# A graph network's first layer end: self term and bias summed by TensorE, all norms before the feature copies, and the last columns of head 0's row broadcast by TensorE

## What was changed

The self term and the bias go into the banks: for each tile TensorE adds an identity product of z + b0 * root, where root is the square root of the degree (`add_loop`), so that the scaling out of the bank does scale and ReLU in one instruction. VectorE norms and scales all four groups and copies the features out afterwards; the features get a second pair of banks. TensorE runs ten filler matmuls before the first transpose (`keep_busy`) and orders the groups anew. Head 0's row is stored and loaded in three pieces; its last quarter is broadcast over the partitions by two TensorE products with 128 equal weight columns (`last_columns`), which ScalarE copies from the banks. The work buffer, the row buffers and the order of the stores move with this. Declarations, the wait counts of the row loads and the copy of the equal columns are left out of the diff below.

```diff
--- before.py
+++ after.py
@@ -146,10 +146,10 @@
         z_res = aux[:, T * F:T * F + 2 * F].rearrange("p (a f) -> p a f", f=F)
         z_part = aux[:, T * F + 2 * F:T * F + 5 * F].bitcast(BF16).rearrange("p (u q f) -> p u q f", u=2, q=3)
         x1 = big[:, N:N + T * F].rearrange("p (t f) -> p t f", f=F)
-        work = big[:, 0:T * F].rearrange("p (t f) -> p t f", f=F)
-        x1_b = work
+        work = big[:, N + T * F:2 * N].rearrange("p (t f) -> p t f", f=F)
+        x1_b = big[:, 0:T * F].rearrange("p (t f) -> p t f", f=F)
         x1_tr = big[:, 2 * N:2 * N + TP * P]
-        s_rows = big[0:2 * H, 2 * N + TP * P:2 * N + 2 * TP * P].rearrange("p (b c) -> p b c", c=4 * P)
+        s_rows = [part[0:2 * H, 4 * P * m:4 * P * (m + 1)] for part in (low_part[7], big[:, 2 * N + 3 * N // 4:3 * N]) for m in range(2)]
         s_row = [big[:, 0:N], big[:, N:2 * N]]
         mask = [big[:, 2 * N + N // 4 * r:2 * N + N // 4 * (r + 1)] for r in range(4)] + [mask_4[:, :]]
...
+        w_head0 = early[:, 2 * F + 2 * FN + 2 * H:2 * F + 2 * FN + 2 * H + 2 * P].rearrange("p (e m) -> p e m", e=2)
         w2_d = low_part[8][:, 0:K * 2 * F].rearrange("p (k o) -> p k o", k=K)
         fold = low_part[8][:, K * 2 * F:K * 2 * F + 2 * F].rearrange("p (m f) -> p m f", m=2)
...
@@ -446,9 +446,9 @@
                 chain.do(nc.gpsimd.tensor_tensor(z_res[:, 1:2, :], z_res[:, 0:1, :], z_part[:, u, 1:2, :], ALU.subtract))
                 nc.gpsimd.tensor_copy(z_part[:, u, 2:3, :], z_res[:, 1:2, :]).then_inc(z_ready, 1)
-                chain.do(nc.gpsimd.tensor_tensor(xw[:, t, :], xw[:, t, :], d, ALU.mult))
-                chain.do(nc.gpsimd.tensor_tensor(xw[:, t, :], xw[:, t, :], b0_b[:, :].unsqueeze(1), ALU.add))
-            pool.sem_inc(zb_ready, 1)
+                r = root[:, t].unsqueeze(2).to_broadcast([P, 1, F])
+                chain.do(nc.gpsimd.tensor_tensor(z_res[:, 0:1, :], b0_b[:, :].unsqueeze(1), r, ALU.mult))
+                nc.gpsimd.tensor_tensor(xw[:, t, :], xw[:, t, :], z_res[:, 0:1, :], ALU.add).then_inc(loop_ready, 1)
             pool.wait_ge(nmax_part, 1)
             nc.gpsimd.partition_all_reduce(nmax[:, 1, :], nmax[:, 0, :], P, RMAX).then_inc(nmax_ready, 1)
...
@@ -522,30 +522,53 @@
             def evacuate(b):
                 for t in range(8 * b, 8 * b + 8):
-                    nc.scalar.activation(work[:, t, :], bank[b][:, t % 8 * F:(t % 8 + 1) * F], ACT.Copy, scale=dinv[:, t:t + 1])\
+                    nc.scalar.activation(work[:, t, :], bank[b][:, t % 8 * F:(t % 8 + 1) * F], ACT.Relu, scale=dinv[:, t:t + 1])\
                         .then_inc(l0_evacuated, 1)
             act.wait_ge(stage_read_dve, T)
             act.wait_ge(dinv_ready, T)
-            for b in range(GROUPS + 2):
-                if b + 1 < GROUPS:
-
-                    if b + 1 < GROUPS - 1:
-                        act.wait_ge(bank_summed, b + 2)
-                    else:
-                        act.wait_ge(rows_free, T + 4)
-                    evacuate(b + 1)
-                if b < GROUPS:
-                    square(work, xw, b + 1, b)
-                if 1 <= b <= GROUPS:
-                    norm_root(b, 8 * b - 8, 8 * b)
-                    copy_transposed(x1_tr, b - 1, GROUPS + b)
-                if 2 <= b:
-
-                    act.wait_ge(srow_done, b - 1)
-                    nc.scalar.activation(s_rows[:, b - 2, :], bank[b - 2][0:2 * H, :], ACT.Copy).then_inc(srow_copied, 1)
+            def store_rows(b):
+                act.wait_ge(srow_done, b + 1)
+                nc.scalar.activation(s_rows[b], bank[b % 2][0:2 * H, :], ACT.Copy).then_inc(srow_copied, 1)
+
+            def evacuated_square(b):
+                square(work, xw, b + 1, b)
+
+            def normed(b):
+                norm_root(b + 1, 8 * b, 8 * b + 8)
+
+            def transposed(b):
+                copy_transposed(x1_tr, b, GROUPS + b + 1)
+
+            act.wait_ge(bank_summed, 2)
+            evacuate(1)
+            evacuated_square(0)
+            act.wait_ge(bank_summed, 3)
+            evacuate(2)
+            evacuated_square(1)
+            normed(0)
+            act.wait_ge(rows_free, T + 4)
+            evacuate(3)
+            evacuated_square(2)
+            transposed(0)
+            normed(1)
+            evacuated_square(3)
+            normed(2)
+            transposed(1)
+            normed(3)
+            store_rows(0)
+            store_rows(1)
+            transposed(2)
+            transposed(3)
+            store_rows(2)
+
+            last = s_row[0][:, (T - 8) * P:T * P].rearrange("p (k a c) -> p a k c", a=2, c=P)
+            for e in range(2):
+                act.wait_ge(last_cols_done, e + 1)
+                nc.scalar.activation(last[:, e, :, :], bank[4 + e][:, :].rearrange("p (k c) -> p k c", c=P), ACT.Copy).then_inc(last_cols_made, 1)
+            store_rows(3)
             for m in range(2):
                 act.wait_ge(exp_in, m + 1)
...
@@ -555,6 +578,8 @@
             chain.do(nc.scalar.activation(root[:, 0:1], epsc[:, 0:1], ACT.Sigmoid))
             na = sum(not on_dve(k) for k in range(STEPS))
+            act.wait_ge(last_cols_made, 2)
+
             def cast_next(pr, q):
                 act.wait_ge(g_left, 6 * pr + 4 + q)
@@ -570,6 +595,9 @@
                             cast_next(pr, (k - 18) // 6)
                         if on_dve(k):
                             continue
+                        if k == 3:
+                            act.wait_ge(srow_stored, 2 * 16 * GROUPS)
+                            act.sem_inc(act_passed, 1)
                         act.wait_ge(mask_free, buffer_free(pr, k))
                         act.sem_inc(act_passed, 1)
                         nc.scalar.activation(mask[k % RING].bitcast(FP8), s_row[e], ACT.Sigmoid,
...
@@ -678,8 +706,16 @@
                     last.then_inc(prod_done, 1)
+            def add_loop(j):
+
+                pe.wait_ge(loop_ready, j + 1)
+                return nc.tensor.matmul(bank[j // 8][:, (j % 8) * F:(j % 8 + 1) * F], ident[:, :], xw[:, j, :],
+                                        start=False, stop=(j == T - 1), skip_group_check=True)
+
             for j in range(T):
                 pe.wait_ge(z_ready, j + 1)
+                if j >= 1:
+                    add_loop(j - 1)
                 for it in range(T):
                     for q in range(3):
                         last = nc.tensor.matmul(bank[it // 8][:, (it % 8) * F:(it % 8 + 1) * F],
@@ -687,28 +723,67 @@
                                                 start=(j == 0 and it % 8 == 0 and q == 0), stop=(j == T - 1), skip_group_check=True)
                     if j == T - 1 and it % 8 == 7 and it < T - 1:
                         last.then_inc(bank_summed, 1)
+                if j == T - 1:
+                    last = add_loop(j)
                 last.then_inc(rows_free, 1)
             def self_rows(b):
-                nc.tensor.matmul(bank[b][0:2 * H, :], ws_d[:, :, :].rearrange("p e h -> p (e h)"), x1_tr[:, 4 * b * P:4 * (b + 1) * P],
+                if b >= 2:
+                    pe.wait_ge(srow_copied, b - 1)
+                nc.tensor.matmul(bank[b % 2][0:2 * H, :], ws_d[:, :, :].rearrange("p e h -> p (e h)"), x1_tr[:, 4 * b * P:4 * (b + 1) * P],
                                  start=True, stop=True).then_inc(srow_done, 1)
-            pe.wait_ge(w1_ready, 1)
-            for b in range(GROUPS):
-                pe.wait_ge(x1_ready, b + 1)
-                pe.wait_ge(tr_copied, GROUPS + b - 1)
-                transpose_group(x1, bank[4 + b % 2], b).then_inc(tr_done, 1)
-                pe.wait_ge(tr_copied, GROUPS + b + 1)
-                self_rows(b)
+            def keep_busy(n):
+
+                for _ in range(n):
+                    nc.tensor.matmul(bank[5][:, :], adj8[:, 0, 0:P].bitcast(FP8), adj8[:, 0, 0:512].bitcast(FP8), start=True, stop=True)
+
+            def features(b):
+
                 for k in range(4):
-                    if b >= 1 and k % 2 == 0:
-                        pe.wait_ge(feat_copied, 2 * b - 1 + k // 2)
-                    last = nc.tensor.matmul(bank[6 + k // 2][:, k % 2 * 2 * FN:(k % 2 + 1) * 2 * FN], x1_tr[:, (4 * b + k) * P:(4 * b + k + 1) * P],
+                    if b >= 2 and k % 2 == 0:
+                        pe.wait_ge(feat_copied, 2 * b - 3 + k // 2)
+                    last = nc.tensor.matmul(bank[FEAT_BANKS[b % 2][k // 2]][:, k % 2 * 2 * FN:(k % 2 + 1) * 2 * FN],
+                                            x1_tr[:, (4 * b + k) * P:(4 * b + k + 1) * P],
                                             w1_d[:, :, :].rearrange("p e n -> p (e n)"), start=True, stop=True)
                     if k % 2 == 1:
                         last.then_inc(feat_done, 1)
+            def last_columns():
+
+                for e in range(2):
+                    nc.tensor.matmul(bank[4 + e][:, :], w_head0[:, e, :], x1_tr[:, 4 * (GROUPS - 1) * P:4 * GROUPS * P],
```

(117 more changed lines are left out.)

## What the kernel has to compute

```python
def _L0_gnn_ref(x, adj, W, b):
    deg = adj.sum(axis=0) + 1.0
    dinv = jnp.where(deg > 0, jax.lax.rsqrt(deg), 0.0)
    xw = x @ W
    z = dinv[:, None] * xw
    out = dinv[:, None] * (adj.T @ z + z) + b
    return jax.nn.relu(out)
def _L1_gnn_ref(X, A, W, att_self, att_neigh, bias):      # H = 8 heads of D = 8
    feats = (X @ W).reshape(-1, H, D)
    a_self = jnp.einsum('nhd,hd->nh', feats, att_self)
    a_neigh = jnp.einsum('nhd,hd->nh', feats, att_neigh)
    scores = jax.nn.leaky_relu(a_self.T[:, :, None] + a_neigh.T[:, None, :], negative_slope=0.2)
    attn = jax.nn.softmax(scores + (-10000000000.0 * (1.0 - A))[None, :, :], axis=-1)
    out = jnp.einsum('hij,jhd->ihd', attn, feats) + bias[None, :, :]
    return jax.nn.relu(out.reshape(-1, H * D))
...
x = _layernorm(x + _L0_gnn_ref(x, adj, L0_gnn_W, L0_gnn_b), axis=-1)
x = _layernorm(x + _L1_gnn_ref(x, adj, L1_gnn_W, ...), axis=-1)
x = _layernorm(x + _L2_gnn_ref(x, adj, L2_gnn_weight), axis=-1)
x = _layernorm(x + _L3_gnn_ref(0, x, adj), axis=-1)
```

## Baseline

| quantity | before |
|---|---|
| time, median of 3 runs | 1142.32 us (1141.72 to 1144.19) |
| profiled execution's own time | 1141.22 us |
| its span | 1139.4 us |
| VectorE busy | 948.8 us (83%) |
| ScalarE busy | 903.1 us (79%) |
| TensorE busy, matmul | 834.6 us (73%) |
| chain that ended last, by engine | DVE 36%, PE 25%, DMA 13%, issue 12%, ACT 11% |
| last piece of the adjacency lands | 175.05 us |
| first compare of the mask loop starts | 220.68 us |

### Its profile

How to read it: one execution, slowest core, us unless ns; L and a number is a source line. 1 busy time by engine, 2 the same in 40 slices (tenths; PEclk the granted TensorE clock), 3 DMA queues, 4 the chain that set the end, 5 groups by cost and what they waited for, 6 DMA issues and landing times.

```text
span 1139.4 us, 37566 instructions
## 1 busy us (share of the span) xinstructions
PE 834.6 (73%) x16888; PEld 759.5 (67%) x16888; DVE 948.8 (83%) x1055; ACT 903.1 (79%) x510; POOL 88.8 (8%) x270
## 2 busy tenths in 40 slices
PE   4675765477677666776677765775489999999996
PEld 4675754266667666676677765775478787887784
DVE  3464546799999999999999999999877676779898
ACT  3434343599999999999999997999369686887885
POOL 1444441000000000000000004010000000000000
PEclk8989897688798797988978887889679999999998
DMA  9999990500201001001020020000000000000001
GB/s 337 417 415 418 416 399 23 180 3 3 76 3 45 36 2 76 3 9 71 3 76 3 3 77 2 28 20 2 2 1 1 1 1 1 1 1 1 1 6 33
DMA packets 21885, 90.97 MB, mean 80 GB/s; under 512 B 11232, under 2 KB 11488, under 8 KB 12512
## 3 DMA queue, kind: packets, MB, share of 16 engines
q1 hardware_dynamic: 20832, 88.35, 19.7%
q10 hardware_dynamic: 896, 0.20, 0.1%
HBM read 86.31 MB, written 2.23 MB: 78 GB/s over the span
## 4 chain that ended last, share of the span: by engine, by line
DVE 36%; PE 25%; DMA 13%; issue 12%; ACT 11%; DVEq 1%; SPq 1%; POOL 0%; ACTq 0%; POOLq 0%
PE bank L762 17%; DMA big<-in_adj_dram 13%; DVE big L965 11%; DVE big L956 11%; ACT big L575 6%; ACT low L575 4%; DVE ring L1060 3%; PE bank L725 2%; DVE adj L817 2%; PE bank L776 2%; DVE low L956 1%; DVE low L935 1%; PE bank L773 1%; DVE low L944 1%; PE bank L733 1%
## 5 line engine op out<-in xcount | busy, mean ns | idle before, releaser
L575 ACT ACTIVATE big<-big,low 128x4096 fp8e4<-128x4096 f32 x108 | 394.6, 3695 | 12.0 <-PE bank L725 8.4
L725 PE MATMUL bank<-low,big 128*128 128x54 bf16 x6656 | 241.9, 197 | 147.9 <-DVE big L956 142.3
L725 PEld LDWEIGHTS bank<-low,big 128*128 128x128 fp8e4 x6656 | 223.0, 104 | 155.6 <-issue 155.6
L956 DVE TENSOR_TENSOR big<-big,adj 128x1024 int32<-128x1024 int32 x208 | 254.0, 1245 | 6.6 <-ACT big L575 4.2
L762 PE MATMUL bank<-ring,rhs 128*128 128x512 f32 x1024 | 248.2, 397 | 7.9 <-DVE ring L1060 6.9
L598 ACT ACTIVATE ring<-adj 128x2048 fp32r<-128x2048 fp8e4 x112 | 209.4, 1910 | 40.0 <-PE bank L762 40.0
L965 DVE TENSOR_SCALAR big<-big,low 128x4096 uint8<-128x4096 f32 x100 | 234.5, 2345 | 0.7 <-DVE low L982 0.5
L762 PEld LDWEIGHTS bank<-ring,rhs 128*128 128x128 f32 x1024 | 189.9, 189 | 53.3 <-DVE ring L1060 13.4
L1060 DVE CAST ring<-adj 128x2048 fp32r<-128x2048 fp8e4 x144 | 173.8, 1223 | 38.9 <-PE bank L762 38.1
L575 ACT ACTIVATE low<-big,low 128x4096 fp8e4<-128x4096 f32 x48 | 177.3, 3694 | 0.0
L733 PE MATMUL bank<-low,adj 128*128 128x54 bf16 x4096 | 174.0, 199 | 0.0
(11 more groups left out here) (132 smaller groups left out, 480.7 us busy)
## 6 DMA issues: line engine op xcount, KB each, us to landing
big<-in_adj_dram SPq DMA_DIRECT2D x64, 1024.0 KB, 12.8
big<-scratch_rows SPq DMA_DIRECT2D x7, 2048.0 KB, 8.4
big<-scratch_rows SPq DMA_DIRECT2D x4, 512.0 KB, 4.0
feat<-in_x_dram SPq DMA_DIRECT2D x2, 512.0 KB, 5.8
scratch_x<-big SPq DMA_DIRECT2D x4, 256.0 KB, 3.5
big<-scratch_x SPq DMA_DIRECT2D x1, 1024.0 KB, 5.1
out_dram<-feat SPq DMA_DIRECT2D x8, 128.0 KB, 2.0
scratch_rows<-big SPq DMA_DIRECT2D x8, 16.0 KB
```

Source lines behind the costliest of these rows:

```text
L575: nc.scalar.activation(mask[k % RING].bitcast(FP8), s_row[e], ACT.Sigmoid, bias=k_cur[:, k:k + 1], scale=STEP, saturate=False).then_inc(cm ...
L725: last = nc.tensor.matmul(bank[SUM_BANKS[e][it // PER_BANK]][:, c0:c0 + C3], m8[:, it * P:(it + 1) * P], g[:, jt, e, :, :].rearrange("p q ...
L956: v.tensor_tensor(m32, m32, a32, ALU.bitwise_and).then_inc(mask_ready, 1)
```

## Timing with the edit

Run time stayed within half a per cent, down by 0.38%.

| quantity | before | after |
|---|---|---|
| time, median of 20 runs each | 1143.04 us (1138.12 to 1144.95) | 1137.97 us (1136.07 to 1141.46) |
| ratio of the times, 95% interval | | 0.9962 (0.9953 to 0.9971) |
| profiled execution's own time, span | 1141.22, 1139.4 us | 1138.64, 1136.9 us |
| first compare of the mask loop starts | 220.68 us | 212.58 us |

The ratio is 4.3 us in 1143 (0.0038 x 1143); the medians are 5.1 us apart. The chain of waits of the kernel after (start us, duration us, what) answers to the earlier trace rows. Before, it ended in the store and the load of the row; now it runs through TensorE's products and ScalarE's copies, table loads and exponentials.

What follows compares the result with a forecast made beforehand. No engine was taken as full between the last adjacency rows and the second layer's first mask; a chain of waits bounds it. First compare 5.5 us earlier, some 0.3 us loop-matmul cost counted in, gives 1136.8 us, range 1133.5 to 1140.8.

Steps and rivals of the forecast that it cites:

- First compare 5.5 us earlier: Start of the second layer's mask loop: its first compare on ScalarE was to come 5.5 us earlier than 220.68 us.
- mixed clocks: TensorE before the mask loop: partly half, partly full clock expected with filler and fuller work; half was granted from 190 to 200 us.
- The third self row: TensorE's queue ahead of the mask loop: third self row expected at about 206.5 us, the broadcasts at about 208.5 us.
- Two paths end alike: Before the first compare: the row's copy, store and load end at 214 us, ScalarE's copies, table loads and exponentials at 215.
- The shift of that first compare is nearly the whole effect: Whole kernel: adjacency load sets the pace earlier, mask loop later, so the first compare's shift, 5.5 us, is nearly all.
- The rival: TensorE before the mask loop: half clock until broadcasts end, first compare at 223 us, kernel 1144.8 us; no separate chance given.

## Looking back

### Why the prediction held its number, and the step of it that failed

The main cause of the gain is the shorter stage between the last adjacency rows and the first mask compare: the compare starts at 212.58 us in place of 220.68, 8.1 us earlier. What shortened it is several parts together, each seen by undoing it alone, by the start of the first compare in one trace each: self term and bias put back on GpSimd and VectorE 4.5 us later (of which 1.4 us is the later first scaling and the rest goes with a granted clock of 0.50 from 190 to 203 us in that trace, so the part itself has no price yet), the last quarter of head 0's row through DRAM again 2.5 us, the feature copies put back between the norms 1.3 us, no filler matmuls 0.7 us. By the time, only the row's part leans to a loss (ratio to before 0.9975 against 0.9962, intervals overlapping); the kernel with self term and bias put back is even faster than the whole change (1135.80 us, ratio 0.9934, 0.9919 to 0.9949), as it lacks the stop told next. So no single part's worth in time is shown.

The main cause of what is missing is a stop of TensorE inside the mask loop that the change brought by moving the loop in TensorE's program. With 24 small matmuls of no other use ahead of the loop the stop was gone, and the time fell to 1134.12 us, ratio 0.9922 (0.9907 to 0.9937). So the change without the stop is worth 0.0078 x 1143 = 8.9 us, near what its trace shows (the compare 6.9 us earlier, at 213.77 us, and the loop 1.3 us shorter than before). The stop gave back about half: 0.9962 - 0.9922 = 0.0040, 4.6 us by the times (the intervals are apart, by 0.0016 or 1.8 us at the least) and 3.6 us by the loop's length in the two traces (601.4 and 597.8 us).

Step by step:

- **The time, 1136.8 us, range 1133.5 to 1140.8.** Measured 1137.97 us. The forecast came close in part by luck: two of its terms were wrong in opposite directions, the compare by 2.6 us and the loop, by the two traces, by 2.3 us.
- **First compare 5.5 us earlier**, by mixed clocks on TensorE. Too small: 8.1 us. The third self row ended at 204.2 us, not 206.5, and the broadcasts at 206.1, not 208.5. The granted clock was 0.83 from 190 to 200 us; mixed clocks were forecast, but slower ones. Without the filler the clock was 0.66 there and the compare only 0.7 us later, so most of it is not the filler's; that the closer rounds of matmuls did it is argued, not shown.
- **Two paths end alike, the row's load at 214 us and ScalarE's copies, table loads and exponentials at 215.** ScalarE ended last: it stood 0.35 us behind its own small copy and not at all for the row's load. They were indeed near each other: with the loop moved by 24 matmuls ScalarE's path took the same times, but it waited 1.53 us for the load. With the quarter through DRAM again it waited 5.49 us for the load, and the compare came at 215.11 us.
- **"The shift of that first compare is nearly the whole effect".** This is the step that failed. The loop was taken as fixed, but took 601.4 us in place of 599.1. At each of the three returns to its start TensorE stopped for 1.8 to 2.1 us behind the 17th matmul of the first mask, and ScalarE, which is busy nearly all of the loop, stood 1.4 to 1.7 us for a mask buffer each time. The profiles of before, after and the six variants fall in two heaps with nothing between: with the stop the loop's middle two pairs of heads took 293.3 to 294.6 us, without it 291.4 to 291.8. The stop's place moved with the code: behind 17 matmuls after the change, behind 25 without the ten filler matmuls, behind 20 without the broadcasts; nowhere before the change, nor with the loop moved by 24 matmuls, nor with the 64 identity matmuls out.
- **The rival, TensorE at half clock until the broadcasts end, 1144.8 us.** It did not come about: the granted clock was 1.00 in every window from 196 to 206 us, and even without the filler the time was 1137.02 us. Nearest to it came the trace with self term and bias put back, at half clock until 203 us, with the compare at 217.08 us where the rival had 223.

That the stop is a wait for TensorE's own program is shown in so far as it moves with the code, comes at each return of the loop, waits for nothing else in the profile, and is tied in time to an instruction packet of 0.02 MB. In the kernels before and after and in the one with the loop moved, that packet starts 0.3 to 0.4 us behind the loop's first matmul at every return, whether or not there is a stop. Each of the 12 stops ends 1.2 to 1.6 us behind the packet's end, so the stop is the shorter the later its place: 1.35 to 1.75 us behind 25 matmuls, 1.77 to 2.05 us behind 17 after the change. The Trainium skill, page "Runtime: NRT & Kernel Launch", section "Instruction fetch mechanics", says that the program is fetched in blocks of 16 KiB, ahead in sequence only, and that a taken branch to a block that isn't at hand makes the engine wait for its fetch. The trace agrees in the packet's size and in that a return is followed by a wait, 2.05 us; but the wait shown stands 17 matmuls behind the return, not at it.

Not settled: the last stage, behind the mask loop, took 319.6 to 322.9 us in these eight profiles, in no order of the kernels (319.6 before, 322.9 after). Its granted clock goes with it: 0.95 in the four profiles of 319.6 to 320.2 us, 0.94 in the four of 321.6 to 322.9. The 3.3 us between the profiles of before and after are read as scatter of single executions; that the change has no part in it isn't shown. The filler alone, in the kernel before, left the time as it was (ratio 1.0004, 0.9991 to 1.0016), though its one trace showed the compare 4.1 us earlier.

### What to carry to other kernels

A change ahead of a loop can slow the loop without touching it: compare the loop's own length in the two traces before crediting the change with what the end shows, and look at the first instructions after each return. Where an engine stops there with nothing to wait for, move its loop by a few cheap instructions in idle time and measure; here this gave 4.6 us, about as much as the tuning itself (4.3 us). And where two paths are near each other, undo one part at a time by the trace: undoing one of four parts moved the first compare by 0.7 to 4.5 us, never by the whole 8.1, and the largest of these shifts was mostly a lower granted clock, so the clock belongs beside each such number.

### What the runs showed of the hardware that was not expected

- A return to the start of a long loop can stop TensorE in the midst of a run of matmuls: 1.77 to 2.05 us behind 17 of 32, at each of three returns, and the place moves by 8 matmuls when ten are taken out ahead of the loop.
- At each of these returns an instruction packet starts 0.3 to 0.4 us behind the loop's first matmul, in the kernels with the stop and without, and TensorE goes on 1.2 to 1.6 us behind the packet's end if it has run out of matmuls by then.
- Behind ten filler matmuls and an idle gap of 2.78 us the first transposes ran at full clock (0.66 us; granted clock 0.99 from 189 to 192 us), though it fell to 0.58 in the next 4 us. Behind the same ten and a gap of 6.50 us they ran at half clock (1.11 us), and so they did without the filler, 6.30 us behind the last product (1.09 us).
